# Expert routing of a vision block: picking experts for two tiles at a time, one step earlier

### Which function is being tuned?

```python
h = tok(x)                                    # 64 images x 37 tokens x 192
h = h + attn(layernorm(h))                    # layer 1, 12 heads of 16
y = layernorm(h)
z = y + attention(ln(y, g1, b1)) @ proj       # layer 2
xn = ln(z, g2, b2)
logits = xn @ gate_w                          # 8 experts
top, idx = top_k(logits, 2)
gates = softmax(top)                          # of the two picked
moe = sum over the two of gate * (gelu(xn @ w1[e] + b1[e]) @ w2[e] + b2[e])
out = h + z + moe
```

### Which lines change?

The batches of tiles become eleven pairs instead of four batches of four and three of two. Scaling moves from the step behind the statistics to the end of the same step; the logits move one step closer (t + 25), picking goes to the end of the step of the batch's last logits, ranking to the step behind it (last tile + 26), and the scatters of both tiles of a pair to the start of GpSimd's next step (last tile + 27), instead of one tile at the end of each step. On GpSimd the residual now stands ahead of the row split.

```diff
-BATCHES = ((0, 4), (4, 8), (8, 12), (12, 16), (16, 18), (18, 20), (20, 22))
-G4 = 4
-O_AT, N_AT, PICK_AT, RANK_AT = NT + 2, NT + 4, NT + 5, NT + 6
-END = RANK_AT + NT + 4
+BATCHES = tuple((t, t + 2) for t in range(0, NT, 2))
+G4 = 2
+O_AT, N_AT, LOW_AT, RANK_AT, PUT_AT = NT + 2, NT + 3, NT + 4, NT + 4, NT + 5
+END = PUT_AT + NT
 def picked(g):
-    return [b for b, (t0, t1) in enumerate(BATCHES) if t1 - 1 + PICK_AT == g]
+    return [b for b, (t0, t1) in enumerate(BATCHES) if t1 - 1 + N_AT == g]
@@ scale, VectorE
                 if t >= 2:
-                    dve.wait_ge(turn_done, t + 1)
+                    dve.wait_ge(turn_done, t)
                     dve.wait_ge(row_split, t - 1)
@@ VectorE's step
                 if g < STEPS:
                     maxes(g)
-                for b in picked(g):
-                    pick(b)
-                if 0 <= g - O_AT - 1 < NT:
-                    scale(g - O_AT - 1)
...
                     n_stats(g - O_AT)
                 for b in ranked_at(g):
                     give(b)
+                if 0 <= g - O_AT < NT:
+                    scale(g - O_AT)
+                for b in picked(g):
+                    pick(b)
                 if g % 2 == 0 and u + 1 <= NP:
                     k_ev(u + 1)
@@ ScalarE's step
                 if 0 <= g - N_AT < NT:
                     row_hi(g - N_AT)
-                if 0 <= g - N_AT - 1 < NT:
-                    row_two(g - N_AT - 1)
+                if 0 <= g - LOW_AT < NT:
+                    row_two(g - LOW_AT)
@@ GpSimd's step
             for g in range(END):
                 u = g // 2
+                for t0, t1 in BATCHES:
+                    if t1 - 1 + PUT_AT == g:
+                        for t in range(t0, t1):
+                            scatter_x(t)
                 if g % 2 == 0 and u + 2 < 2 * NP:
                     pool.wait_ge(tr_done, u + 2)
...
                 if 0 <= g - N_AT < NT:
-                    row_low(g - N_AT)
-                if 0 <= g - O_AT - 1 < NT:
-                    residual(g - O_AT - 1)
+                    residual(g - N_AT)
+                if 0 <= g - LOW_AT < NT:
+                    row_low(g - LOW_AT)
                 if 0 <= g - O_AT < NT:
                     n_deviation(g - O_AT)
-                for t0, t1 in BATCHES:
-                    j = g - (t1 - 1 + RANK_AT + 1)
-                    if 0 <= j < t1 - t0:
-                        scatter_x(t0 + j)
```

### What does the profiler show before the change?

One profiled execution on the slowest core, in us unless ns is written; L12 is line 12 of the kernel. 1 busy time (PEld: TensorE's weight loads), 2 busy tenths in 40 slices (PEclk: granted clock), 3 DMA queues, 4 the chain that ended last, 5 costly groups with the idle time before them and its releaser, 6 DMA issues.

```text
span 685.8 us, 19143 instructions
## 1 busy us (share of the span) xinstructions
PE 578.5 (84%) x7146; PEld 500.9 (73%) x7147; DVE 336.8 (49%) x788; ACT 264.1 (39%) x471; POOL 307.4 (45%) x460
## 2 busy tenths in 40 slices
PE   3699699999999989999999976207999999999810
PEld 3599588888888868888888865105888889898710
DVE  1244036555565535676756566501545454545505
ACT  0000246556566645666555543103433333333100
POOL 0244325476566651434767567860334333343320
PEclk9799799999999989999999995556999999999965
DMA  4543616464555621110111111212112111111049
GB/s 144 157 158 121 160 60 177 153 168 147 166 152 164 183 75 34 55 42 2 23 23 22 23 30 24 47 41 59 48 52 58 41 53 45 53 62 35 12 80 240
DMA packets 56255, 58.09 MB, mean 85 GB/s; under 512 B 8799, under 2 KB 49998, under 8 KB 56192
## 3 DMA queue, kind: packets, MB, share of 16 engines
q1 hardware_dynamic: 48064, 49.77, 25.4%
q0 software_dynamic: 8128, 7.41, 4.1%
HBM read 31.85 MB, written 26.70 MB: 85 GB/s over the span
## 4 chain that ended last, share of the span: by engine, by line
PE 78%; DMA 7%; POOL 4%; issue 4%; SPq 4%; DVE 2%; ACT 1%; POOLq 0%; DVEq 0%; ACTq 0%
PE psum L632 13%; PE psum L645 11%; PE psum L431 9%; PE psum L433 7%; PE psum L480 5%; PE psum L470 5%; PE psum L506 4%; PE psum L399 4%; DMA embbuf<-in_x 3%; PE psum L455 3%; POOL slots L1207 3%; PE psum L516 2%; PE psum L494 2%; PE psum L456 2%; PE psum L554 2%
## 5 line engine op out<-in xcount | busy, mean ns | idle before, releaser
L1246 POOL DMA_INDIRECT ymoe<-wqka,dest x52 | 62.1, 1195 | 113.3 <-DVE wqka L944 105.4
L762 DVE TENSOR_REDUCE mx<-psum 111x12 f32<-111x1332 f32 x44 | 68.0, 1545 | 56.1 <-PE psum L470 50.2
L431 PE MATMUL psum<-xt_a,wqka 128*128 128x222 f32 x264 | 78.4, 379 | 2.0 <-ACT xt_b L1004 2.0
L433 PE MATMUL psum<-xt_b,wqkb 68*128 68x222 f32 x264 | 73.2, 359 | 0.0
L1207 POOL DMA_INDIRECT slots<-rows,pos_i x44 | 61.2, 1391 | 16.0 <-issue 16.0
L399 PE MATMUL psum<-embbuf 128*111 128x192 f32 x264 | 50.0, 354 | 18.8 <-DMA embbuf<-in_x 12.3
L1034 ACT ACTIVATE ptbuf<-psum 111x1332 f32<-111x1332 f32 x44 | 56.4, 1281 | 21.2 <-PE psum L494 21.2
L399 PEld LDWEIGHTS psum<-embbuf 128*111 128x111 f32 x264 | 47.4, 193 | 20.9 <-issue 13.7
L1109 ACT ACTIVATE qkbuf<-psum 128x1536 f32<-128x1536 f32 x26 | 37.7, 1451 | 63.7 <-DVE wqkb L934 33.0
L632 PE MATMUL psum<-wqka,w1ah 128*128 128x256 f16 x312 | 60.8, 276 | 0.2 <-issue 0.2
L431 PEld LDWEIGHTS psum<-xt_a,wqka 128*128 128x128 f32 x264 | 46.3, 195 | 8.0 <-issue 3.9
(11 more groups left out here) (173 smaller groups left out, 1320.7 us busy)
## 6 DMA issues: line engine op xcount, KB each, us to landing
slots<-w2l SPq DMA_DIRECT2D x16, 970.0 KB, 6.4
embbuf<-in_x SPq DMA_DIRECT2D x11, 666.0 KB, 4.0
embbuf<-in_w SPq DMA_DIRECT2D x24, 192.0 KB, 3.9
embbuf<-in_w SPq DMA_DIRECT2D x8, 576.0 KB, 4.6
embbuf<-in_w SPq DMA_DIRECT2D x8, 384.0 KB, 3.2
ptbuf<-slots SPq DMA_DIRECT2D x13, 194.0 KB, 2.4
vtbuf<-slots SPq DMA_DIRECT2D x13, 194.0 KB, 2.5
rows<-ymoe SPq DMA_DIRECT2D x4, 432.0 KB, 6.3
```

Of the source, the lines that this page charges most:

```text
L431: nc.tensor.matmul(o, wqka[:, l, m * P:(m + 1) * P], xt_a[:, :, :].rearrange("p b t -> p (b t)"), start=True, stop=False)
L433: last = nc.tensor.matmul(o, wqkb[0:AUG, l, m * P:(m + 1) * P], xt_b[:, :, :].rearrange("p b t -> p (b t)"), start=False, stop=True)
L762: V.tensor_reduce(slots_of_mx[:, :, 0:MT], s_ps.rearrange("p i (m t) -> p i m t", t=TT), AX, ALU.max, negate=True).then_inc(max_top, 1)
L1246: pool.indirect_dma_start(ymoe, bass.IndirectOffsetOnAxis(ap=dest[:, p, j:j + 1], axis=0), yg[:, p, j, :], None, bounds_check=last_row, oo ...
```

### How long did it take before?

| what | value |
|---|---|
| time, median of 3 runs | 689.04 us (687.0 to 689.62) |
| profiled execution | 687.79 us, span 685.8 us |
| TensorE busy | 84% of the span |
| VectorE, ScalarE, GpSimd busy | 49%, 39%, 45% |
| mean granted clock of TensorE | 0.915 of full speed |
| the 44 indirect scatters of the rows | 61.2 us busy, 1391 ns each |
| last of these scatters, in the chain that ended last | starts at 456.00 us, takes 1.37 us |
| wait for their rows behind it | 4.58 us |
| first expert product | starts at 469.01 us |

### What was expected?

The prediction took the second attention layer to be bound by an in-order circle, TensorE waiting for VectorE's maxima. 43 us more in the loop less 11 us at the end gave net +32 us: 720 us, range 700 to 742.

### Did it help?

The kernel now needs 9.5% more time.

| | before | after |
|---|---|---|
| time, median | 688.02 us (4 runs, 684.0 to 689.62) | 752.76 us (4 runs, 749.54 to 755.86) |
| ratio | | 1.095, 95% interval 1.088 to 1.102 |
| profiled execution, span | 687.79 us, 685.8 us | 752.34 us, 750.5 us |
| mean granted clock of TensorE | 0.915 | 0.862 |

The account below looks back on a forecast made before the run.

Parts of the forecast that it names:

- the circle: Second attention layer: TensorE waits for VectorE's maxima, these for scaling and picking, and scaling for GpSimd's last operation of that step.
- The forecast of 5.6 us a pair: Attention loop: next maxima at about 363.8 instead of 357.1; less TensorE's slack, 5.6 us more for each pair.
- the 34 forecast: Attention loop, even steps: the sum's term of six pairs at 5.6 us more each.
- The first pick, at step 26: Attention loop: the first pick, with no scatter, was to cost 2.5 us more.
- Steps 40 to 42: Late attention loop: the sum's two pairs without normalisations, at 3.6 us more each.
- The end: Routing behind the last attention step: six tiles instead of ten left to scatter, some 33 us instead of 44, 11 us less.
- forecast +43: Attention loop: six pairs at 5.6, two without normalisations at 3.6, the first pick at 2.5: 43 us more.
- The strongest way to the other side: GpSimd early, scaling never waits, pick fits the slack: only the shorter end remains, about 678 us; faster by over 0.5% 0.10.
- the 1.1 us of slack: Second attention layer, ahead of the transposed scores: maxima end at 350.55, scores start at 351.65, about 1.1 us.

### Why was the prediction right in direction and reached only half of the loss?

**The main cause.** The picking of two experts stands at the end of VectorE's step, behind a scaling that itself waits for GpSimd, and so ahead of the next step's maxima, for which TensorE waits. Before, it stood behind the maxima, where VectorE has idle time, and TensorE was busy for 143.7 of the 146.4 us of the loop. With the picking put back behind the maxima (ranking and scatters one step later with it) the kernel took 703.3 us instead of 752.8, 49 of the 65 us lost. The other way round, in the old kernel with pairs (680.9 us), the picking alone at the end of the step cost 35 us (715.8), with nothing else moved. So its place is worth some 35 to 49 us; the 49 may hold a part of what the scatters cost, since they came to stand in steps without normalisations.

**Direction: right, and the circle in half of the pairs.** The forecast was that an even step's scatters, normalisations, residual, row split and deviation hold VectorE's scaling, that the pick of 3 us follows, and that the maxima and then TensorE are late. The timeline after shows that order in one pair of steps: scatters from 368.64 to 375.08, deviation at 379.17, picking until about 383.2, then the maxima until 384.72, TensorE 2.39 us idle ahead of the scores. In three of the six full pairs scaling waited 2.2 to 3.2 us like this. In the other three it waited only 1.02 us, because GpSimd was through with its queue before the statistics were ready; with no scatter ahead of the deviation at all, in another kernel, it waited 1.01 us. In those pairs the pick's place behind the scaling was enough to make TensorE wait 2.39 to 2.68 us. The forecast of 5.6 us a pair would have been near with TensorE at full clock: kept there by products that nobody reads, the kernel had pairs of 22.7 us in four of six cases, 5.9 to 6.3 us above the 16.4 to 16.8 of before, and of 23.7 and 25.1 us in the other two.

**The step that failed: odd steps were taken as unchanged.** The sum priced the even step of each pair and let the odd step behind it run as before. It did not: in the six pairs from step 28 to 39 the odd steps took 12.9 to 13.3 us instead of 8.3 to 8.7, 28 us in all, while the even ones grew by 21 us, less than the 34 forecast. Of the 49 us more in these pairs, over half lay where none had been put. The cause is TensorE's clock. It was granted at 1.00 (2.4 GHz) throughout this stretch before. After, it stood at 0.50 (1.2 GHz) for most of each of these odd steps, behind the wait ahead of it; its mean over them was 0.61 to 0.64, with TensorE busy without a gap. Kept busy through the waits, the same odd steps took 8.7 us. Over the whole loop TensorE was busy for 186.0 us instead of 143.7, which is some 42 us, mostly the lower clock, against 27 us more of idle time. The Trainium skill, TensorE: Matmul & The Clock Gate, in its section HAM oscillation — how this bites in real kernels, describes this pattern, a wait in each round after which each round starts at half rate. This trace agrees with the pattern: 0.50 for 6.2 us behind a wait of 2.39 us. It differs in two points: the waits that the Trainium skill tells of there are for DMAs and longer than the ones here, and here not every wait was followed by the low clock (behind two waits of 1.64 and 1.65 us, with the picking alone at the end of the step, it stayed at 1.00).

**The two costs do not add up.** Holding the clock gave back only 13 us (739.5 against 752.8). A slow odd step lets the scatters run under it; with a fast one they reach further into the even step, which then took 14.0 to 16.5 us instead of 10.7 to 13.0. So the half clock hides part of GpSimd's queue, and the queue part of the half clock. That fits with the even steps that came out below the forecast.

**The rest of the shortfall lies at the edges of the loop.** The first pick, at step 26, was priced at 2.5 us, and it cost 2.8 there and 5.0 in the half-clock step behind it. Steps 40 to 42 were priced at 7.2 us and cost 12.2: the last two of them had been short before (6.9 and 7.4 us instead of 8), while scaling, picking and the placing that follow one another are as long there as elsewhere, and in step 40 one scatter was issued 4.2 us behind the one ahead of it. Step 24 took 2.7 us longer, which was not in the sum and is no cost of the first scaling: TensorE had no gap there, but a clock of 0.54 instead of 0.68 behind the same wait of 3.09 us, and a kernel with the same scaling had 0.81 and took 9.2 us for this step. Step 25 took 0.5 us more and step 43 another 1.9.

**The end: right.** The routing behind the last attention step was forecast to take 11 us less; it took 9.7 less (36.3 instead of 46.0), since 12 indirect DMAs are left there instead of 22; the forecast had counted ten tiles before, which would be 20.

**Sum.** Loop and its edges +74.2 (forecast +43; the 2.7 of step 24 is clock alone), the end -9.7 (forecast -11), the remaining stretches +0.2, together +64.7, the difference of the profiled spans.

**The strongest way to the other side did not come.** It asked that GpSimd run early enough for the scaling never to wait and that the pick fit into the 1.1 us of slack. But even with the scatters last in GpSimd's step, where scaling waited only 1.0 us, scaling and picking still held the maxima, TensorE waited about 2.1 us in a pair, and the kernel took 732.1 us.

**What stays open.** With the picking back the kernel took 703.3 us, with pairs alone in the old order 680.9. The 22 us between them belong to scaling at the end of the step, the closer stages and the scatters at the head of GpSimd's step. The trace with the picking back points at scaling that waits for GpSimd: TensorE stood 6.8 us in six odd steps for the scaled rows, and 5.4 us more in step 41, where one scatter was issued 4.2 us late. Moving the scatters to the end of the step besides did not recover any of it (713.7 us), but there they stand ahead of the next step's normalisations and hold the scaling just as well (TensorE waits 3.0 us for it in step 30). Scaling was not put back alone, so the split of the 22 us is not shown. Nor is it shown why the clock fell behind some waits and not behind others of the same length.

### What carries over to other kernels?

An operation of 3 us on an engine that is half idle is free behind the operation that the bottleneck waits for, and ahead of it costs what its length exceeds the slack by, here 1.65 us of waiting a pair, and what the waits do to the clock besides, 35 us in all: before moving work closer, look at which instruction of that engine TensorE waits for next, and at which engine the moved work waits for itself. When a sum gives TensorE a new wait in each round, price the step behind the wait at full and at half clock (8.1 to 8.7 us and 12.7 to 13.3 us here), and treat wait and slow step as overlapping, not as additive. And a change of several parts can hide one that is good alone: the smaller batches were worth 7 us here (680.9 against 688.3), and the moves around them cost 72.

### What did the hardware show that was not expected?

- Waits of equal length did not act equally on TensorE's clock. With the picking alone at the end of the step, a wait of 1.65 us was followed by a step at 1.00 (8.13 us), and the next wait of 1.65 us by a step at 0.60 (12.72 us).
- Extra products on TensorE made the kernel faster: 180 products of 128x128 that nobody reads, in nine steps, brought the mean granted clock of the profiled execution from 0.862 to 0.916 and the time from 752.8 to 739.5 us.
- One indirect DMA of GpSimd was issued 4.2 us behind the one ahead of it instead of 0.3, at 447.26 us, the 27th scatter; before, the 27th also stood out, with 2.1 us at 427.75 us, and in the four other kernels that issue the four scatters of a pair together it was the 27th again, with 4.2 us each time. What it waited for the profile does not show.
